# First attention: the next pair's q product between the score products, the k product behind them

### What is the reference?

```python
h = x * jax.lax.rsqrt(jnp.mean(x * x, axis=-1, keepdims=True) + EPS) * norm_w
q, k, v = (proj(w_q), proj(w_k), proj(w_v))          # 128 -> 16 heads of 64
ll = jnp.einsum('bhnqd,bhnkd->bhnqk', qw, kw) * scale # within a window
ll = jnp.where(cm, ll, NEG).reshape(B, H, S, W)
scores = (jnp.einsum('bsd,do->bso', h, scorer_w) + scorer_b)[..., 0]
_, idx = jax.lax.top_k(scores, G)                     # G = 32
lg = jnp.einsum('bhsd,bhgd->bhsg', q, kg) * scale
lg = jnp.where(gmask, lg, NEG)
attn = jax.nn.softmax(jnp.concatenate([ll, lg], axis=-1), axis=-1)
o = ... attn[..., :W] @ vw + attn[..., W:] @ vg
return x + jnp.einsum('bse,ed->bsd', o, w_out)
```

### What does the change do?

From the second step on, the q product of the next pair is issued between the scores of the first and of the second query tile, and its k product right behind the scores. Both come ahead of the value products of even steps. The scores' signal still follows the last score product, and the signal of q and k follows k. The eighth step of a sequence and the very first step of all keep the old order.

```diff
+                def scores_and_next_qk(b, p, c):
+                    n = times(pe, b, PAIRS)
+                    pe.wait_ge(qk_sb, n + (c + 1))
+                    wait(pe, masked_ok, n + c)
+                    for w in range(WIN):
+                        for g in range(2):
+                            r = slice(g * HD, (g + 1) * HD)
+                            mm = pe.matmul(b_s[:, g, w * P:w * P + (w + 1) * P], qkT[r, c % 2, 0, w * P:(w + 1) * P],
+                                           qkT[r, c % 2, 1, 0:(w + 1) * P], start=True, stop=True)
+                        if w == 0:
+                            pe.matmul(b_qk[:, 0:SEQ], m.w_q[:, (c + 1) * P:(c + 2) * P], hT[:, p, :], start=True, stop=True)
+                    mm.then_inc(s_ps, 1)
+                    pe.matmul(b_qk[:, SEQ:2 * SEQ], m.w_k[:, (c + 1) * P:(c + 2) * P], hT[:, p, :], start=True, stop=True).then_inc(qk_ps, 1)
...
                 def step(b, p, heads, before, front):
                     for j in range(PAIRS):
-                        if heads and not (isinstance(b, int) and b == 0 and j == 0):
-                            scores(b, j)
+                        first = isinstance(b, int) and b == 0 and j == 0
+                        if heads and not first:
+                            if j < PAIRS - 1:
+                                scores_and_next_qk(b, p, j)
+                            else:
+                                scores(b, j)
                         at = late(b, j, WEIGH_LAG, heads, before)
                         if at and j % 2 == 0:
                             weigh_values(at[0], p if j >= WEIGH_LAG else 1 - p, at[1])
-                        if heads and j < PAIRS - 1:
+                        if heads and first:
                             project_qk(b, p, j + 1)
```

### What did one profiled run look like?

One profiled execution on the slowest core, in us unless ns is written; L12 is line 12 of the kernel. 1 busy time (PEld: TensorE's weight loads), 2 busy tenths in 40 slices (PEclk: granted clock), 3 DMA queues, 4 the chain that ended last, 5 costly groups with the idle time before them and its releaser, 6 DMA issues. The chain is left out here.

```text
span 2514.2 us, 57678 instructions
## 1 busy us (share of the span) xinstructions
PE 2240.3 (89%) x16717; PEld 1536.6 (61%) x16717; DVE 1934.7 (77%) x4478; ACT 1576.9 (63%) x4330; POOL 1187.2 (47%) x2155
## 2 busy tenths in 40 slices
PE   5999999999999999989899479999999999957666
PEld 3777777777777777766556345555555555535444
DVE  6778777787777777865555478888888888669997
ACT  6666666676666666654323258888887887724443
POOL 4444444444444444437511345565565555245665
PEclk9999999999999999999999789999999999978987
DMA  9100000000000000001122100000000000000000
GB/s 275 34 1 0 0 0 0 0 0 0 0 0 0 0 0 0 0 1 38 55 73 71 34 7 7 5 6 6 4 6 6 6 4 5 2 2 15 15 15 21
DMA packets 55754, 44.87 MB, mean 18 GB/s; under 512 B 6592, under 2 KB 48768, under 8 KB 55680
## 3 DMA queue, kind: packets, MB, share of 16 engines
q1 hardware_dynamic: 48176, 29.58, 4.1%
q0 software_dynamic: 6016, 13.64, 1.8%
q10 hardware_dynamic: 1488, 0.74, 0.1%
HBM read 24.02 MB, written 19.92 MB: 17 GB/s over the span
## 5 line engine op out<-in xcount | busy, mean ns | idle before, releaser
L493 POOL TENSOR_TENSOR a_probs<-a_probs,a_rden 128x256 f32<-128x256 f32 (+1 forms) x512 | 412.3, 826 | 610.1 <-DVE a_rden L580 610.1
L426 ACT ACTIVATE a_probs<-a_masked,a_nmax 128x128 f32<-128x128 f32 (+1 forms) x1024 | 451.7, 447 | 3.9 <-DVE a_nmax L574 0.9
L1677 DVE TENSOR_REDUCE q_nmax<-ps 128x2 f32<-128x512 f32 x512 | 346.2, 688 | 65.5 <-PE ps L1286 63.3
L569 DVE TENSOR_TENSOR a_masked<-ps,a_mask 128x768 f32<-128x768 f32 x256 | 245.2, 958 | 144.2 <-PE ps L287 142.5
L412 ACT ACTIVATE a_qkT<-ps 128x512 f32<-128x512 f32 x256 | 151.8, 593 | 312.7 <-PE ps L277 312.7
L1440 ACT ACTIVATE gate_up<-ps 128x512 f32<-128x512 f32 x512 | 297.2, 605 | 52.1 <-PE ps L1311 44.1
L574 DVE TENSOR_REDUCE a_nmax<-a_masked 128x2 f32<-128x256 f32 (+1 forms) x512 | 259.2, 548 | 8.9
L287 PE MATMUL ps<-a_qkT 64*128 64x128 f32 (+1 forms) x2048 | 237.1, 350 | 2.6 <-ACT a_qkT L412 0.5
L1286 PE MATMUL ps<-pool_a 128*128 128x256 bf16 x1024 | 199.7, 278 | 43.3 <-DVE q_nmax L1677 33.9
L297 PE MATMUL ps<-ident,a_probs 128*128 128x128 f32 x1536 | 209.7, 273 | 1.0 <-POOL a_probs L493 0.9
L297 PEld LDWEIGHTS ps<-ident,a_probs 128*128 128x128 f32 x1536 | 183.7, 141 | 27.4 <-POOL a_probs L493 2.0
(11 more groups left out here) (281 smaller groups left out, 4759.6 us busy)
## 6 DMA issues: line engine op xcount, KB each, us to landing
sorted_x<-pool_a SPq DMA_DIRECT2D x5, 1024.0 KB, 10.5
e_x<-sorted_x SPq DMA_DIRECT2D x80, 64.0 KB, 1.8
sorted_y<-e_y POOLq DMA_DIRECT2D x40, 128.0 KB, 2.2
x_all<-in_x SPq DMA_DIRECT2D x8, 512.0 KB, 7.4
gate_up<-in_gate_up SPq DMA_DIRECT2D x1, 4096.0 KB, 15.2
out<-f_o SPq DMA_DIRECT2D x32, 128.0 KB, 1.8
sorted_x<-b_rows,slot POOLq DMA_INDIRECT x64
sorted_x<-pool_a SPq DMA_DIRECT2D x16, 64.0 KB, 1.5
```

The costliest lines, as they stand in the source:

```text
L426: e = act.activation(probs[:, c % 2, g, part], masked[:, c % 2, g, part], ACT.Exp, bias=nmax[:, c % 2, w, g:g + 1], accum_out=den[:, c % 2 ...
L493: g.tensor_tensor(part, part, spread(rden[:, c % 2, w, :], (w + 1) * P), ALU.mult).then_inc(p_ok, 1)
L569: v.tensor_tensor(masked[:, c % 2], b_s[:, :, 0:COLS], across(row, 2), ALU.add).then_inc(masked_ok, 1)
L1677: v.tensor_reduce(nmax[:, :, h], b_rows[h % 2].rearrange("p (w t) -> p w t", w=WIN), AX.X, ALU.max, negate=True).then_inc(max_ok, 1)
```

### How fast was the old version?

| what | before |
|---|---|
| time, median of 3 runs | 2515.84 us (2515.22 to 2519.47) |
| profiled execution, its time | 2516.09 us |
| its span | 2514.2 us |
| TensorE matmuls (PE) busy | 2240.3 us, 89% |
| TensorE weight loads (PEld) busy | 1536.6 us, 61% |
| VectorE (DVE) busy | 1934.7 us, 77% |
| ScalarE (ACT) busy | 1576.9 us, 63% |
| GpSimd (POOL) busy | 1187.2 us, 47% |

### What was predicted before the run?

The prediction took TensorE, by how tightly its products follow, to bound the kernel. Crossings 45 us, plus 13 us in even steps, less 13 us of waits, on 2515.84 us gave about 2561 us, slower, range 2519 to 2597 us.

### Faster or slower?

The kernel now takes 2618.84 us (median of 4 runs, 2615.91 to 2620.46), beside 2517.65 us before (median of 4 runs). The ratio is 1.04, with a 95% interval of 1.0382 to 1.0418: 101 us slower.

The account below looks back on a forecast made before the run.

Parts of the forecast that it names:

- TensorE sets the time of this stretch: First attention, 100 to 1000 us: TensorE busy 898.29 of 900 us, other engines at most 715, so product packing counts.
- Each crossing costs 0.1 us: On TensorE, a full-array product following half-row ones starts about 0.1 us late; the same was taken in both directions.
- Two more crossings in each of 223 steps: Order scores, q, scores, k: one more crossing into the second query tile's scores, one into k; 45 us in all.
- 13 us more in even steps: Four even steps per sequence: k ahead of the half-column value products adds 0.1 us x 128 = 13 us.
- 13 us back from the scores' wait on ScalarE's copy: Even steps: earlier q and k shorten this wait by at most 0.2 us, two steps per sequence, 13 us.
- the slack of two steps: Scores reach VectorE about 0.6 us later, but transposes lag two steps behind, so this was expected to hold.

### Why was the prediction wrong, and what made the kernel slower?

The mechanism that was forecast is there, and the kernel became slower, as forecast; but its price was put at half of what it is. The main cause: TensorE loses about 0.2 us whenever it goes from products that use 64 of its rows (the scores) to products that use the whole array (q and k), or back, and the change puts two more such crossings into each of 223 steps (seven of the eight steps of each of 32 sequences, without the very first step). At 0.40 us a step that is 89 of the 101 us.

Four runs show it, two pairs of old and new order with the same score products. With score products over all 128 rows (each score then is the sum of two heads' scores, so only the time counts), the new order cost nothing over the old one: 2596.74 against 2620.73 us, 24 us less as a wait of the scores on ScalarE's copy went away, and scores, q and k took 2.17 us of an odd step in both. With half-row score products that cannot run side by side (both heads on the same 64 rows), the new order cost 98.7 us over the old one (2780.42 against 2681.72 us), as it did in the change itself (101 us). So neither the order, nor the signals that come later, nor a lost overlap of the two heads makes the difference. The size of a crossing is measured; that one half of it is the emptying of the array and the other a load that nothing covers is the reading that fits the starts, and no run separates the two.

The half ahead of the load shows in these rows of the kernel before: v products (L269), once ahead of scores (L287) and once ahead of the output product (L325).

```profile
637.02 1.02 PE L269 MATMUL ps<-w_v,a_hT 128*128 128x512 f32 x2
637.97 0.93 PE L287 MATMUL ps<-a_qkT 64*128 64x128 f32 x8
640.45 1.02 PE L269 MATMUL ps<-w_v,a_hT 128*128 128x512 f32 x2
641.31 1.05 PE L325 MATMUL ps<-w_out,a_oT 128*128 128x128 f32 x8
```

Point by point:

- **TensorE sets the time of this stretch, and only the packing of its products counts.** Held. From 100 to 1000 us its row shows 900 of 900 us busy after the change, VectorE, the next, 659 us, and the products are the same.
- **Each crossing costs 0.1 us.** This is the step that failed, by its size: a crossing costs 0.2 us. The 0.1 us was read from q, which before the change takes 0.53 us behind the scores, where k behind q takes 0.44 us. That difference is one half of a crossing: the weight load that nothing covers. The other half lies ahead of the load, which begins only after the last products of the other kind, and this time was hidden in the 0.86 us of the scores. It could be read before the change, from the rows above: the v product takes 0.86 us ahead of the output product (640.45 to 641.31) and 0.95 us ahead of the scores (637.02 to 637.97). In the new order q has both halves: it takes 0.63 us between half-row products, and 0.44 us between full ones. The Trainium skill's page "TensorEngine Tiling (Array Packing)", section "Tiling Modes", says that changing the tiling mode, and not merely the tile, drains the engine. The trace agrees by the 0.09 us that v takes longer ahead of the scores, and shows the load behind it as the second half.
- **Two more crossings in each of 223 steps.** Held as a count. Odd steps grew by 0.40 us (3.47 to 3.87 us), 223 x 0.40 = 89 us, where 45 us had been put down.
- **13 us more in even steps, as k and the values now meet, and 13 us back from the scores' wait on ScalarE's copy.** The wait went (from 100 to 1000 us the loads of the scores had stood idle for 54.0 us put down to ScalarE's copy, now for none), but little time came back: transposes followed by scores took 0.85 us with the wait and 0.80 us without it. The 0.2 us that was put down for the wait came from comparing with transposes ahead of the output product (0.65 us), where no crossing follows; ahead of half-row scores the crossing stands where the wait had been. Where the scores fill the array, the same wait gave back more: 0.85 us became 0.72 us. With q and k moved ahead of the values alone, and the scores left together, the kernel took 2530.43 us, 10 us more than before (2520.16 us beside it). So this pair of terms is about +10 us, where it had been summed to 0.
- **VectorE gets the scores later, but the slack of two steps holds.** Held, though the scores come about 0.8 us later and not 0.6 us (in an odd step VectorE begins to mask 1.81 us after the first score product, where it was 0.98 us): from 100 to 1000 us the profile names no engine that TensorE's matmuls or weight loads waited for, and alternating full-array products, which delays the scores' signal in the same way, cost nothing.

The sum with the measured sizes is 89 + 10 = 99 us; 101 us were measured. The split alone, from 2530.43 us to 2618.84 us, is 88 us.

### What carries over to other kernels?

Put products of one array shape next to each other. Here a crossing between half and full array cost time twice, about 0.1 us ahead of the weight load and about 0.1 us for the load that nothing covered. Price such a crossing by how long the *same* product takes between neighbours of its own kind and between those of the other (q: 0.44 and 0.63 us); the delay of the product behind the crossing was only half of it. Removing a wait returns no more than what the next bound leaves: here a crossing stood ready in its place, and 0.05 us came back of 0.2.

### What did the runs show of the hardware that had not been expected?

The prediction had not looked at this: with q and k between the scores, score products that ran over the whole array, one after the other, were faster than half-row products of two heads side by side: 2596.74 against 2618.84 us (the former kernel sums the two heads' scores, so it shows a time and is no replacement). Side by side saves streaming: the scores, kept together, took 0.86 us, and those over all rows 1.30 us. Split by q, the half-row scores bring four crossings into a step, which cost more than that: an odd step took 3.87 us with them and 3.72 us with scores over all rows.
